# Softmax times values as plain fp32 in four 32-row tiles, in a fused attention and feed-forward kernel

## What was changed

`attend` becomes 16 fp32 matmuls a stage, each with the 32 rows of one batch as contraction and a PSUM bank for each of the four batches of a tile. The split copies `p_st`, `v_st` (fp32r) and `v_lo` go; GpSimd copies the values of the stage to `v_st` in fp32. `o_high` and `o_low` work by batch instead of by tile and come together after the third projection, `project_out` waits for all four, and the last stage loses its special order. Banks are named anew, the second conditional mix writes its last four tiles to banks of their own, where they stay, and the transposes of `w8` come before the last `project_out`.

```diff
+        v_st = sb("v_st", [P, TPU, HD])
         q_ps = bank[0:3]
-        s_ps = bank[3]
-        o_ps = bank[4:6]
-        w_ps = bank[6:8]
+        w_ps = bank[2:4]
+        o_ps = bank[4:8]
+        s_ps = bank[4]
+        v_ps = bank[6:8]
+        wT_ps = bank[0:2]
+        y_ps = [bank[0], bank[1], bank[0], bank[1], bank[4], bank[5], bank[6], bank[7]]
...
+        by_tile = lambda a: a[:].rearrange("p (j h t) -> p j h t", j=TPU, h=REP)
+        by_batch = lambda a, b: a[:].rearrange("p j (h c t) -> p j h c t", h=REP, c=BPT)[:, :, :, b, :]
...
+                pool.tensor_copy(v_st[:], v_all[:, r * TPU:(r + 1) * TPU, bass.ds(g * HD, HD)]).then_inc(v_st_done, 1)
...
-            def p_high(g, r):
...
-                for b in range(BPT):
-                    s = slice(T * b, T * b + T)
-                    act.activation(p_st[b // 2][s, :, b % 2, :], p_tr[s, :, :], ACT.Copy).then_inc(p_hi_done, 1)
...
+            def o_high(g, r, b):
                 u = 2 * g + r
+                act.wait_ge(pv_mm, BPT * u + b + 1)
+                act.activation(by_batch(o_hi, b), by_tile(o_ps[b]), ACT.Copy).then_inc(o_hi_done, 1)
...
+            def attend(g, r):
                 u = 2 * g + r
...
+                pe.wait_ge(v_st_done, u + 1)
+                pe.wait_ge(soft_step, SOFT_STEPS * (u + 1))
+                for j in range(TPU):
+                    for b in range(BPT):
+                        own = slice(T * b, T * (b + 1))
+                        mm = pe.matmul(o_ps[b][:, j * P:(j + 1) * P], v_st[own, j, :], p_tr[own, j * REP:(j + 1) * REP, :],
+                                       start=True, stop=True)
+                        if j == TPU - 1:
+                            mm.then_inc(pv_mm, 1)
...
                 if j == 0:
                     pe.wait_ge(wo_lo_done, REP * (g + 1))
+                    pe.wait_ge(o_lo_done, BPT * (u + 1))
...
-                project(*cur, range(ITEMS - 1 if last else ITEMS))
+                project(*cur, range(0, 3))
+                if last is not None:
+                    attend(*last)
+                project(*cur, range(3, ITEMS))
                 for i in late_values[0]:
                     values(i)
                 if last is not None:
-                    attend(*last, 0)
-                    attend(*last, 1)
-                    project(*cur, range(ITEMS - 1, ITEMS))
-                    for j in range(2):
-                        project_out(*last, j)
-                        attend(*last, j + 2)
-                        if early_scores and j == 0:
-                            scores(*cur)
-                if not early_scores:
-                    scores(*cur)
+                    project_out(*last, 0)
+                    project_out(*last, 1)
+                scores(*cur)
...
             last = (KV - 1, 1)
-            for t in range(TPU - 1):
-                mix2(t)
-            attend(*last, 0)
-            attend(*last, 1)
-            mix2(TPU - 1)
+            mix2(0)
+            mix2(1)
+            attend(*last)
+            mix2(2)
+            mix2(3)
             project_out(*last, 0)
-            attend(*last, 2)
             project_out(*last, 1)
             mix2(TPU)
-            attend(*last, 3)
             project_out(*last, 2)
             mix2(TPU + 1)
+            turn_w8()
             project_out(*last, 3)
...
-                dve.tensor_tensor(by_t(q_swap[b][:]), by_t(q_swap[b][:]), sin_b, ALU.mult)
                 dve.tensor_tensor(by_t(q_cos[b][:]), by_t(q_ps[ITEM_BANK[k]][:]), cos_b,
-                                  ALU.mult).then_inc(rope_mul, 1)
+                                  ALU.mult).then_inc(rope_cos, 1)
+                dve.tensor_tensor(by_t(q_swap[b][:]), by_t(q_swap[b][:]), sin_b, ALU.mult).then_inc(rope_mul, 1)
...
-            def p_low(g, r):
...
-                    dve.tensor_tensor(p_st[b // 2][T * other:T * other + T, :, b % 2, :], p_tr[s, :, :],
-                                      p_st[b // 2][s, :, b % 2, :].bitcast(F32), ALU.subtract).then_inc(p_lo_done, 1)
```

More of the change, by code:

```diff
@@ L110, in build @@
         s_rec = sb("s_rec", [P, TPU * REP])
-        p_st = [sb(f"p_st{i}", [P, TPU * REP, 2, T], F32R) for i in range(2)]
-        v_st = [sb(f"v_st{i}", [P, TPU, HD], F32R) for i in range(2)]
-        v_lo = [sb(f"v_lo{i}", [P, TPU, HD], F32R) for i in range(2)]
+        v_st = sb("v_st", [P, TPU, HD])
         wbd2 = sb("wbd2", [P, TILES, BPT, T])
@@ L148, in build @@
         qk_hi_done, qk_lo_done, wo_hi_done, wo_lo_done = (sem(n) for n in ("qk_hi_done", "qk_lo_done", "wo_hi_done", "wo_lo_done"))
-        proj_mm, swap_done, rope_mul, rope_done = sem("proj_mm"), sem("swap_done"), sem("rope_mul"), sem("rope_done")
+        proj_mm, swap_done, rope_done = sem("proj_mm"), sem("swap_done"), sem("rope_done")
+        rope_cos, rope_mul = sem("rope_cos"), sem("rope_mul")
         scores_mm, soft_step, exp_done = sem("scores_mm"), sem("soft_step"), sem("exp_done")
-        p_hi_done, p_lo_done, v_hi_done, v_lo_done = (sem(n) for n in ("p_hi_done", "p_lo_done", "v_hi_done", "v_lo_done"))
+        v_st_done = sem("v_st_done")
         pv_mm, o_hi_done, o_lo_done, wo_mm, acc_done = (sem(n) for n in ("pv_mm", "o_hi_done", "o_lo_done", "wo_mm", "acc_done"))
@@ L259, in _ @@
         def _(pool):
[L260 to L263, removed]
             def qk_lo(g):
@@ L277, in wo_lo_split, with v_stage @@
                                        ALU.subtract).then_inc(wo_lo_done, 1)
-            def v_low(g, r):
+            def v_stage(g, r):
                 u = 2 * g + r
                 if isinstance(g, int) and u == 0:
[L283 to L289, removed]
+                    pool.wait_ge(v_copied, 2 * TILES)
+                else:
+                    pool.wait_ge(pv_mm, BPT * u)
+                pool.tensor_copy(v_st[:], v_all[:, r * TPU:(r + 1) * TPU, bass.ds(g * HD, HD)]).then_inc(v_st_done, 1)
             def rope_add(g, r, k):
@@ L325, in stage @@
                     qk_lo(split_qk)
[L326 to L329, removed]
+                v_stage(*cur)
             stage((0, 0))
@@ L404, in swap @@
                 act.activation(q_swap[b][P // 2:P, :], ps[0:P // 2, :], ACT.Copy).then_inc(swap_done, 1)
[L406 to L417, removed]
             def exponent(g, r):
@@ L422, in exponent, with stage @@
                 act.activation(s_exp[:], s_nat[:], ACT.Exp, scale=SCALE).then_inc(exp_done, 1)
-            def p_high(g, r):
+            def o_high(g, r, b):
                 u = 2 * g + r
[L426 to L430, removed]
-                for b in range(BPT):
-                    s = slice(T * b, T * b + T)
-                    act.activation(p_st[b // 2][s, :, b % 2, :], p_tr[s, :, :], ACT.Copy).then_inc(p_hi_done, 1)
[L435 to L442, removed]
+                act.wait_ge(pv_mm, BPT * u + b + 1)
+                act.activation(by_batch(o_hi, b), by_tile(o_ps[b]), ACT.Copy).then_inc(o_hi_done, 1)
             qk_high(0, range(ITEMS))
             wo_high(0, range(REP))
-            def stage(cur, last, split_wo=None, split_qk=None, early_scores=False):
+            def stage(cur, last, split_wo=None, split_qk=None):
                 if split_wo is not None:
@@ L456, in stage @@
                 if last is not None:
-                    o_high(*last, 0)
+                    for b in range(BPT):
+                        o_high(*last, b)
                 swap(*cur, 3)
-                if last is not None:
-                    o_high(*last, 1)
                 swap(*cur, 4)
                 if split_qk is not None:
[L463 to L469, removed]
+                    qk_high(split_qk, range(0, 4))
+                exponent(*cur)
                 if split_qk is not None:
                     qk_high(split_qk, range(4, 5))
[L472 to L480, removed]
             stage((0, 0), None)
@@ L487, in _ @@
             stage((KV - 1, 0), (KV - 2, 1))
-            stage((KV - 1, 1), (KV - 1, 0), split_wo=KV - 1, early_scores=True)
+            stage((KV - 1, 1), (KV - 1, 0), split_wo=KV - 1)
             def y_copy(t):
@@ L493, in y_copy @@
                     act.wait_ge(qk_lo_done, KV * ITEMS)
[L494 to L497, removed]
+                act.activation(y_t(t), y_ps[t][:], ACT.Copy).then_inc(y_copied, 1)
             last = (KV - 1, 1)
-            for t in range(TPU - 1):
[L501 to L509, removed]
+            y_copy(0)
+            y_copy(1)
+            for b in range(BPT):
+                o_high(*last, b)
+            y_copy(2)
+            y_copy(3)
             for h in range(2):
                 act.wait_ge(wT_mm, h + 1)
-                src = o_ps[h][:].bitcast(BF16).rearrange("p (a c o) -> p a c o", a=2, c=KC)
+                src = wT_ps[h][:].bitcast(BF16).rearrange("p (a c o) -> p a c o", a=2, c=KC)
                 for i in range(2):
@@ L599, in values @@
                 rows = slice(t * P, (t + 1) * P)
```

(132 more changed lines are left out.)

5 lines of the change are left out of this document (2 added, 3 removed).

## The computation

```python
# x: (32, 32, 512) fp32; 32 batches of 32 rows. H, KV, HD, HID = 32, 8, 128, 512
c = einsum('bct,bcd->bdt', x, cond_weights[itok])      # conditional mix of the 32 rows
q, k, v = rope(c @ wq), rope(c @ wk), c @ wv           # 32 query heads, 8 key/value heads
att = softmax(where(tril, q @ k.T / sqrt(HD), -inf))   # 32 x 32 per batch and head
x = x + (att @ v).reshape(B, T, H * HD) @ wo
y = einsum('bct,bcd->bdt', x, cond2_weights[itok])     # second conditional mix
x = x + fp8_quantized_linear(y)                        # per-tensor scales: a maximum over all of y
```

## The kernel as it stood

| | |
|---|---|
| median of three runs | 572.55 us |
| the profiled execution's own span | 571.9 us |
| TensorE matmul busy | 536.6 us (94%) |
| TensorE weight load busy | 432.6 us (76%) |
| VectorE busy | 423.0 us (74%) |
| ScalarE busy | 299.0 us (52%) |
| GpSimd busy | 278.4 us (49%) |
| the chain that ended last | PE 67%, DVE 16%, issue 7%, ACT 7% |

### Profiler output for the unedited kernel

How to read it: one execution, slowest core, us unless ns; L and a number is a source line. 1 busy time by engine, 2 the same in 40 slices (tenths; PEclk the granted TensorE clock), 3 DMA queues, 4 the chain that set the end, 5 groups by cost and what they waited for, 6 DMA issues and landing times.

```text
span 571.9 us, 8828 instructions
## 1 busy us (share of the span) xinstructions
PE 536.6 (94%) x2987; PEld 432.6 (76%) x2988; DVE 423.0 (74%) x600; ACT 299.0 (52%) x504; POOL 278.4 (49%) x204
## 2 busy tenths in 40 slices
PE   4999999999999999999999999999999999899690
PEld 2987888888788878887888888878887888688420
DVE  5647366877697769776978697869777867776786
ACT  2503317563756475647564756475557555543724
POOL 6418314833684268327832774277427743720002
PEclk8899999999999999999999999999999999989866
DMA  7441300110111011101110220012002000000003
GB/s 250 161 148 43 123 2 1 42 52 1 47 55 66 0 56 51 58 0 65 53 47 0 73 68 24 0 73 84 7 0 73 6 0 1 0 2 1 1 0 147
DMA packets 18046, 26.87 MB, mean 47 GB/s; under 512 B 1995, under 2 KB 6219, under 8 KB 18028
## 3 DMA queue, kind: packets, MB, share of 16 engines
q1 hardware_dynamic: 18028, 26.63, 13.4%
HBM read 24.53 MB, written 2.10 MB: 47 GB/s over the span
## 4 chain that ended last, share of the span: by engine, by line
PE 67%; DVE 16%; issue 7%; ACT 7%; POOL 1%; DMA 1%; SPq 0%; DVEq 0%; ACTq 0%; POOLq 0%
PE bank L585 19%; PE bank L587 18%; PE bank L586 18%; PE bank L648 3%; PE bank L649 3%; PE bank L763 2%; DVE s_nat L855 2%; PE bank L633 2%; ACT p_st L433 1%; DVE s_nat L863 1%; PE bank L577 1%; DVE p_tr L868 1%; DVE s_sum L859 1%; DVE s_nat L849 1%; DVE s_nat L851 1%
## 5 line engine op out<-in xcount | busy, mean ns | idle before, releaser
L838 DVE TENSOR_TENSOR q_swap<-q_swap,cst 128x512 f32<-128x512 f32 x80 | 75.5, 944 | 68.5 <-ACT q_swap L404 68.4
L300 POOL TENSOR_TENSOR q_rot<-q_cos,q_swap 128x512 f32<-128x512 f32 x64 | 82.4, 1293 | 55.7 <-DVE q_cos L839 55.7
L585 PE MATMUL bank<-hT_hi,wq_hi 128*128 128x512 f32 x256 | 101.3, 396 | 4.4 <-DVE q_cos L839 4.4
L585 PE MATMUL bank<-wo_hi,o_hi 128*128 128x512 f32 x256 | 102.3, 400 | 0.4 <-issue 0.4
L587 PE MATMUL bank<-wo_hi,o_lo 128*128 128x512 f32 x256 | 100.9, 394 | 0.0
L586 PE MATMUL bank<-wo_lo,o_hi 128*128 128x512 f32 x256 | 100.5, 393 | 0.0
L587 PE MATMUL bank<-hT_hi,wq_lo 128*128 128x512 f32 x256 | 100.0, 391 | 0.0
L586 PE MATMUL bank<-hT_lo,wq_hi 128*128 128x512 f32 x256 | 100.0, 391 | 0.0
L403 ACT ACTIVATE q_swap<-bank 64x512 f32<-64x512 f32 x80 | 47.7, 596 | 63.1 <-POOL k_rot L300 24.6
L287 POOL TENSOR_TENSOR v_lo<-v_all,v_st 64x512 fp32r<-64x512 f32 x32 | 47.6, 1487 | 67.4 <-ACT v_st L414 64.6
L442 ACT ACTIVATE o_hi<-bank 128x512 fp32r<-128x512 f32 x64 | 38.1, 597 | 60.5 <-PE bank L649 60.1
(11 more groups left out here) (148 smaller groups left out, 947.9 us busy)
## 6 DMA issues: line engine op xcount, KB each, us to landing
raw_q<-in_L_attn_wq SPq DMA_DIRECT2D x8, 1024.0 KB, 5.5
raw_o<-in_L_attn_wo SPq DMA_DIRECT2D x8, 1024.0 KB, 5.3
xacc<-in_x SPq DMA_DIRECT2D x4, 512.0 KB, 8.4
raw_k<-in_L_attn_wk SPq DMA_DIRECT2D x8, 256.0 KB, 2.8
out<-xacc SPq DMA_DIRECT2D x8, 256.0 KB, 2.0
raw_o<-in_L_attn_wv SPq DMA_DIRECT2D x1, 1024.0 KB, 7.2
raw_q<-in_L_attn_wv SPq DMA_DIRECT2D x1, 1024.0 KB, 6.9
q_rot<-in_L_ffn_qweight SPq DMA_DIRECT2D x1, 1024.0 KB
```

The source lines that it names most:

```text
L300: pool.tensor_tensor(dst, q_cos[b][:], q_swap[b][:], ALU.add).then_inc(rope_done, 1)
L585: pe.matmul(dst, l_hi, r_hi, start=(i == 0), stop=False)
L838: dve.tensor_tensor(by_t(q_swap[b][:]), by_t(q_swap[b][:]), sin_b, ALU.mult)
```

## On the chip

Faster: a run takes 3.6% less time than it did.

The changed kernel takes 550.18 us (median of four runs, 550.07 to 550.8) against 571.55 us for the kernel before in the same session (569.96 to 573.87): ratio 0.9639, 95% interval 0.9601 to 0.9677, so 21.4 us less. The profiled executions have spans of 548.4 and 571.9 us, 23.5 us apart. After, span and time of one execution differ by 1.8 us (550.2 us for a span of 548.4); by that the profiled execution of before lies at the slow end of its spread.

What follows compares the result with a forecast made beforehand. The prediction took TensorE, without slack in the repeated stage, as the bound, so only its work and waits count. From 572.5 us it took 10 us of TensorE work and 3 us of waits: 559.5, say 560 us, range 552 to 576.

Steps and rivals of the forecast that it cites:

- TensorE's work: Product with the values: 16 small fp32 matmuls a stage take 1.3 us instead of 1.9, 10 us less in all.
- The condition: Product with the values: four row tiles overlap as four column tiles do, with 0.2 us for the switches.
- The strongest way to the slow side: Product with the values: row tiles do not overlap, 2 us more a stage, near 601 us; chance of slower 0.16.
- The waits: Next stage's rotations: TensorE waited 4.4 us in all for them, of which 3 us are taken back.
- the prediction's opening: Repeated stage: TensorE has no slack, its matmuls run back to back; other engines show only where it waits.
- The reason given for them: VectorE and ScalarE lose the probabilities' split (630 ns each on ScalarE), so next stage's rotations start earlier.
- The end: Last stage: the 2.69 us wait before the scores goes, but less work covers the last softmax; no net gain.
- The other half of its sentence: Last stage: the first output projection waits for all four batches' splits; no net gain counted there.
- The two projections that should cover the product's split: Between rotations 2 and 3: about 5.5 us of VectorE and ScalarE work behind two 2.7 us projections just fits.

## Review

### Why the prediction was right in its main term and wrong in the size of the whole

The prediction was 560 us (552 to 576), 12.5 us less; measured were 550.18 us, 21.4 us less, below the range. The main cause is TensorE's own work in the product of probabilities and values. A stage is the distance between two starts of the scores. Without waits a stage took 27.70 us (the kernel before with nothing but the cosine product moved first) and takes 27.04 us now: 0.66 us in each of 16 stages, 10.6 us. The second cause, nearly as large, is that TensorE no longer waits for the rotation: 8 us. The end gives the rest, 1 to 3 us.

**TensorE's work, forecast 10 us: right.** The step was forecast at 1.3 us with its switches, against 1.9 us before, with the scores as the model. It is 1.10 us from start to start, and the neighbours' starts add 0.20 us: 1.30 us. The old form, with its own neighbours, took 1.98 us. The condition, that four row tiles overlap, holds when the matmuls go from tile to tile: with the loops exchanged, so that four matmuls on one row tile and one PSUM bank follow each other, the block takes 2.75 us and the kernel 574.63 us (one run), so that nothing at all would have been gained. The Trainium skill, "TensorE: Matmul & The Clock Gate", section "Part 3: Packing small matmuls — row/col tiling", says that a weight load overlaps matmuls in flight only when its row group differs; by that, going from tile to tile is the order to choose, and 1.10 against 2.75 us agrees. "TensorEngine Tiling (Array Packing)", section "Key Properties", says in the Trainium skill that a change of tiling mode drains TensorE; the trace agrees, with starts of 0.32 and 0.34 us where 0.227 is the rule, on either side of a tiled block.

**The strongest way to the slow side, forecast 601 us: right in kind, wrong in price.** It took 118 ns for each instruction from full-array matmuls. Serial row tiles take 86 ns, and the kernel would have been 3 to 4 us slower than before rather than 29.

**The waits, forecast 3 us: the step that failed most.** The prediction took 3 us back of "4.4 us in all", the idle time that the page of the profile gives for eight waits. These are waits for a PSUM bank: the fourth projection of a stage writes the bank that VectorE's cosine product of the key must first have read. The waits cost 8: the kernel before with the cosine product moved first, and nothing else, took 562.77 against 570.87 us (4 to 12 us less by the interval). By the starts of TensorE's matmuls it is 8.1 us too: 7.14 us in the first 14 distances between the scores of neighbouring stages and 0.94 us in the last stage. The idle column starts when the last matmul has ended, 0.39 us after its start, while a stream starts one every 0.227 us. So each listed wait hides up to 0.16 us, and the refill behind it adds 0.11 us. A start that is only 0.07 us late is no idle time at all, and there were six of those. One wait listed as 0.83 us was 1.11 us lost. The lengths of the stages, 27.76 to 28.84 us before, would have shown the whole of it. With it fell the prediction's opening, that the matmuls of the repeated stage run back to back: in 14 of the 16 stages one projection started late.

**The reason given for them, that the rotations start earlier without the split of the probabilities: true, and not needed.** With that split put back into the changed kernel its stages stayed within 0.11 us of 27.04, and with the sine product moved first as well within 0.17. So its going is not what keeps the waits away. Nor is it ruled out as enough by itself. What releases the bank late is a chain with several links, and in the kernel before it was late by up to 0.9 us. In the changed kernel the bank is released 4.5 us before it is needed. Of that room the split put back takes 1.8 us, the old order of the two products 0.6 us, and both together 3.1 us. Of the 2.4 us between the late bank and the 1.4 us of room that are then left, 1.2 us are the later projection (the product with the values now stands ahead of it), and 1.2 us an earlier cosine product, for which no link was tried singly. The new order alone ended the waits in the kernel before. By these figures the split's removal alone, at 1.8 us, would have done it too; this is an estimate, and no run left out the split alone.

**The end, forecast as no net gain: wrong by 1 to 3 us.** The prediction said that the wait before the last scores goes and comes back because the last softmax is covered by less work. That is what happens if only the order changes: the kernel before with a plain last stage took 569.34 us, 1.5 us less within an interval that includes nothing, with a wait of 2.42 us for the split instead. But the change also shortens the softmax's way to TensorE. Without split the last product with the values does not wait; with it put back it waits 2.32 us, the granted clock is 0.70 over the 5.6 us behind it, and the kernel takes 553.54 us. The prediction had the lighter work of VectorE and ScalarE in hand for the stages and did not apply it where it counts, at the one place where nothing else covers it. The other half of its sentence held: the first of the last output projections does wait for the four splits, 1.25 us. The transposes of `w8`, moved forward, gave nothing that the rows show: a wait of 1.0 us stands where they stood.

**The two projections that should cover the product's split: right.** No stage shows a wait there, each is 27.04 us.

The sum: 10.6 us of TensorE's work, 8.1 us of waits, and 2.7 us that remain of 21.4, which is a remainder and not a measurement. The rows give less. From the scores of stage 15 to the maximum over y the kernel before with the cosine product first took 59.27 us and the changed kernel 56.75 (59.40 with the split put back), and 1.3 of these 2.5 us are the two products with the values: 1.2 us for the end. Against the profiled execution of before the end is larger, since that one spent 3 us at a granted clock of 0.50 behind its wait. The kernel before with the cosine first had a wait of 2.45 us at the same place and kept a clock of 1.00 behind it, so that stretch is not in every run, and it is not counted as the change's.

### What to carry to other kernels

Small products with 32 rows of contraction cost little on TensorE here when four row tiles alternate with a PSUM bank each; issue them from tile to tile, and not four in a row on one tile and bank. Where TensorE streams, read a wait from the distances between starts and from the lengths of the stages, not from the idle column: here 4.4 us listed were about 8 us lost. When work leaves the other engines, measure the room between the release of a bank and its use: where 0.9 us was lacking, moving the one instruction that frees the bank ahead of one that does not gave 8 us, and where 4.5 us were left, 5 us of copies a stage cost next to nothing. Look above all for the place where TensorE has nothing to cover the work, the last stage. And when a wait goes, putting one cause back and seeing no wait shows that this cause is not needed, not that it did nothing: look at how much room it takes.

### What the hardware showed that was not expected

The order of 16 small fp32 matmuls alone, and with it that of their row tiles and banks, changes their time by a factor of 2.5 (1.10 and 2.75 us).

VectorE's operations with both inputs in SBUF can stretch while GpSimd works: the softmax's subtraction took 1.84 us in a stage of the kernel before where GpSimd's split of the values started with it, and takes 0.69 us where GpSimd is idle; the sine product had a mean of 944 ns before and 792 ns after, the cosine product, which reads PSUM and its table in SBUF, 681 and 691 ns. The Trainium skill, "SBUF — State Buffer", section "Who interferes with whom", says that a VectorE instruction with two SBUF inputs contends with a GpSimd instruction that reads SBUF; these rows agree, and the cosine product, with one SBUF input, does not stretch.

It is not always VectorE that gives way, and the lengths of the stages go with it. In three stages of the kernel before, the subtraction took 1.84 or 1.85 us and GpSimd's first instruction beside it 1.30 us; these are the stages of 28.8 us. In three others the subtraction took 0.69 us and GpSimd's instruction 1.86 us; these are 28.4 us long.

Waits of about the same length on TensorE were followed by different clocks: 2.69 us by 0.50 for 3 us, 2.32 us by a mean of 0.70 over 5.6 us, 2.45 us and 2.42 us by 1.00. What else decides it stays open.
